# A vision tower on one core: the router pass moved into linear attention, the mixing matrix beside the last quad, the expert choice among the mixing quads

**Profiler page.** How to read it: one execution, slowest core, us unless ns; L and a number is a source line. 1 busy time by engine, 2 the same in 40 slices (tenths; PEclk the granted TensorE clock), 3 DMA queues, 4 the chain that set the end, 5 groups by cost and what they waited for, 6 DMA issues and landing times.

```text
span 5366.0 us, 145852 instructions
## 1 busy us (share of the span) xinstructions
PE 4636.3 (86%) x54254; PEld 3762.5 (70%) x54254; DVE 2879.7 (54%) x8133; ACT 1838.2 (34%) x4162; POOL 1547.0 (29%) x2206
## 2 busy tenths in 40 slices
PE   6989879897889969898798979899798978888698
PEld 6678757786677857787576856687577866766466
DVE  3446654565555654565545655466545655556432
ACT  1234333343324423244233433343333433344211
POOL 0123412342223411242123422234113322244244
PEclk8999979997899979998799979999799978999699
DMA  3001001010010001100010001010010100100233
GB/s 142 20 9 31 19 14 49 23 30 15 29 34 27 17 14 43 30 26 20 11 46 28 26 15 37 26 29 16 16 52 19 31 18 27 36 1 1 72 103 85
DMA packets 124659, 173.28 MB, mean 32 GB/s; under 512 B 6565, under 2 KB 116258, under 8 KB 122018
## 3 DMA queue, kind: packets, MB, share of 16 engines
q1 hardware_dynamic: 117794, 155.18, 9.6%
q0 software_dynamic: 6528, 13.51, 0.9%
HBM read 123.45 MB, written 45.23 MB: 31 GB/s over the span
## 4 chain that ended last, share of the span: by engine, by line
PE 57%; issue 21%; DVE 10%; POOL 7%; ACT 2%; DVEq 1%; DMA 1%; POOLq 0%; ACTq 0%; SPq 0%
PE PS L626 10%; PE PS L644 7%; PE PS L456 6%; PE PS L480 4%; PE PS L448 4%; PE PS L965 3%; POOL U L2023 2%; PE PS L975 2%; PE PS L846 2%; PE PS L802 2%; POOL qk L1984 2%; PE PS L828 2%; POOL U L2027 2%; PE PS L748 2%; DVE bns L1367 1%
## 5 line engine op out<-in xcount | busy, mean ns | idle before, releaser
L626 PE MATMUL PS<-xT,W 96*128 96x448 f32 x1344 | 564.7, 580 | 34.2 <-DVE U L1553 29.1
L1006 ACT ACTIVATE xT<-PS 96x448 f32<-96x448 f32 x560 | 288.8, 536 | 629.9 <-PE PS L448 624.0
L626 PEld LDWEIGHTS PS<-xT,W 96*128 96x128 f32 x1344 | 273.6, 206 | 294.6 <-issue 285.1
L1941 POOL TENSOR_TENSOR hc<-hc,W 112x768 f32 x112 | 202.7, 1809 | 893.0 <-DVE xh L1359 893.0
L480 PE MATMUL PS<-W,xs 128*112 128x192 f32 x2240 | 415.7, 336 | 45.0 <-issue 18.7
L644 PE MATMUL PS<-W,U 128*112 128x192 f32 x2688 | 450.2, 328 | 0.7 <-ACT U L1058 0.7
L1058 ACT ACTIVATE U<-PS,W 128x448 f32<-128x448 f32 x336 | 213.1, 634 | 660.3 <-PE PS L626 660.3
L644 PEld LDWEIGHTS PS<-W,U 128*112 128x112 f32 x2688 | 434.0, 177 | 3.5 <-ACT U L1058 1.8
L448 PE MATMUL PS<-W,xh 112*96 112x112 f32 x2240 | 346.4, 294 | 89.3 <-DVE xh L1359 76.0
L1722 DVE TENSOR_TENSOR U<-PS,cq 112x384 f32<-112x384 f32 x448 | 184.2, 453 | 441.2 <-PE PS L846 441.0
L1711 DVE TENSOR_TENSOR U<-PS,W 112x336 f32<-112x336 f32 x896 | 392.3, 500 | 43.0 <-PE PS L802 33.6
(11 more groups left out here) (288 smaller groups left out, 8809.5 us busy)
## 6 DMA issues: line engine op xcount, KB each, us to landing
xs<-xin SPq DMA_DIRECT2D x112, 560.0 KB, 4.1
U<-packed SPq DMA_DIRECT2D x16, 1440.0 KB, 6.2
rows<-h SPq DMA_DIRECT2D x56, 343.0 KB
out<-U SPq DMA_DIRECT2D x56, 336.0 KB, 2.9
W<-wi SPq DMA_DIRECT2D x16, 576.0 KB, 4.9
hc<-wo_e SPq DMA_DIRECT2D x16, 576.0 KB, 5.7
W<-packed SPq DMA_DIRECT2D x1, 5472.0 KB, 15.7
W<-packed SPq DMA_DIRECT2D x1, 3840.0 KB, 13.7
```

The costliest lines, as they stand in the source:

```text
L626: m = mm(PS[:, 2 + f % 4, 0:4 * T], halves["fc1"][:, k, f * 128:(f + 1) * 128], xT[:, k, :, :].rearrange("p c t -> p (c t)"), start=k == 0 ...
L1006: A(xT[:, :, 2 * p:2 * p + 2, :], bank(bk, DH, 4 * T).rearrange("p (k c t) -> p k c t", k=2, c=2), ACT.Copy).then_inc(S["xt_ready"], 1)
```

**Timings so far.**

| | before |
|---|---|
| median of 3 runs | 5355.01 us (5351.86 to 5359.9) |
| the profiled execution's own time | 5367.83 us |
| its span | 5366.0 us |
| PE busy | 4636.3 us (86%) |
| DVE busy | 2879.7 us (54%) |
| ACT busy | 1838.2 us (34%) |
| POOL busy | 1547.0 us (29%) |
| mean granted TensorE clock | 0.909 |
| chain that ended last | PE 57%, issue 21%, DVE 10%, POOL 7%, ACT 2% |

**Reference program.**

```python
h = _L0_tok_ref(x, W, b)                                   # 3x3 convolution, stride 2
h = h + _L0_attn_ref(_layernorm(h), ...)                   # q, k normed over tokens; d x d softmax per head
h = h + _L0_ffn_ref(_layernorm(h), ...)                    # gelu MLP; 6 class tokens by gated atoms
h = h + _L1_attn_ref(_layernorm(h), ...)                   # rope, three weighted cumulative k v sums
h = h + _L1_ffn_ref(_layernorm(h), ...)                    # the switch layer:
    var = mean(x ** 2);  normed = x * rsqrt(var + EPS) * ln_w
    probs = softmax(normed @ w_router);  expert_idx = argmax(probs)
    onehot = one_hot(expert_idx, E);  priority = cumsum(onehot, axis=1)
    keep = onehot * (priority <= CAP)                      # 64 places for each expert and image
    combined = dispatch(keep, wo @ relu(wi @ normed))
    return x + max(probs) * where(routed, combined, normed)
```

**Modification.** The pass over the quads for the router is gone. In attention, quad i carries the router work of quad i - 2: VectorE normalises it into `xh`, TensorE turns it into bank 6 and forms the logits directly with tokens on the partitions (before: experts on the partitions, and a turn back). The last two quads of the router follow the last quad of attention. The chain for the next image's mixing matrix is cut in pieces that stand between those steps. The expert choice comes after that chain, in pieces between the mixing quads; its last piece stands ahead of the feed-forward. ScalarE, not VectorE, normalises the mixing quads, with a bias `nbias0` that VectorE keeps in the convolution.

```diff
 # TensorE, attention
-                def carried(i, c, last):
+                def carried(i, c, last, routed=False):
...
+                    if routed and c < 2:
+                        pe.wait_ge(S["kt_out"], 4 * g + c + 3)
+                        turn_routed(i - 2, c)
+                    elif routed and c == 2:
+                        pe.wait_ge(S["qt_out"], 4 * g + 4)
+                        logits(i - 2)
...
                             if not last:
                                 pe.wait_ge(S["qt_out"], 4 * (b * NQ + i) + 4)
+                                if routed:
+                                    pe.wait_ge(S["lg_out"], b * NQ + i)
                                 turn_pair(i + 1, 0)
...
+                def turn_routed(n, p):
+                    g = b * NQ + n
+                    pe.wait_ge(S["rt_xh"], 2 * g + p + 1)
+                    for j in range(2):
+                        for k in range(2):
+                            t = tr(PS[0:DH, 6, (2 * k + j) * T:(2 * k + j + 1) * T],
+                                   xh[:, 2 * p + j, k * DH:(k + 1) * DH], ident[0:T, 0:T])
+                    t.then_inc(S["rt_turned"], 1)
+
+                def logits(n):
+                    g = b * NQ + n
+                    pe.wait_ge(S["rt_xt"], 2 * g + 2)
+                    for c in range(4):
+                        for k in range(2):
+                            m = mm(PS[0:T, 6, 4 * T + c * E:4 * T + (c + 1) * E], xT[:, k, c, :], halves["router"][:, k, 0:E],
+                                   start=k == 0, stop=k == 1)
+                    m.then_inc(S["lg_done"], 1)
...
 # TensorE, after attention (stage_i, its pass and the sums of the choice are gone)
+                pe.wait_ge(S["lg_out"], b * NQ + NQ - 1)
+                turn_routed(NQ - 2, 0)
+                pe.wait_ge(S["rt_xt"], 2 * (b * NQ + NQ - 2) + 1)
+                turn_routed(NQ - 2, 1)
+                logits(NQ - 2)
+                turn_outputs(NQ - 1, 0, last=True)
+                if more:
+                    chain_mirror(b + 1)
+                    chain_products(b + 1)
+                turn_outputs(NQ - 1, 1, last=True)
+                project_outputs(NQ - 1, 0, last=True)
+                if more:
+                    chain_logits(b + 1)
+                project_outputs(NQ - 1, 1, last=True)
+                pe.wait_ge(S["lg_out"], b * NQ + NQ)
+                turn_routed(NQ - 1, 0)
...
+                turn_routed(NQ - 1, 1)
+                if more:
+                    chain_projected(b + 1)
+                logits(NQ - 1)
+                if more:
+                    chain_mixing(b + 1)
 # ScalarE, attention quad
-                        if c == 0 and not last:
-                            normal(i + 1)
...
+                    state_out(i, 0)
+                    if not last and not routed:
+                        normal(i + 1)
+                    keys_turned(i, 2)
+                    if routed:
+                        routed_turned(i - 2, 0)
+                    queries_turned(i, 2)
...
+                    state_out(i, 1)
+                    if routed:
+                        x_out(i - 2)
+                    keys_turned(i, 3)
+                    if routed:
+                        routed_turned(i - 2, 1)
+                    queries_turned(i, 3)
+                    if routed and not last:
+                        normal(i + 1, behind=i - 2)
+                    state_out(i, 2)
+                    if routed:
+                        logits_kept(i - 2)
 # ScalarE, mixing
-                with act.Fori(0, NQ) as i:
-                    xt_out(b * (TPASS * NQ) + i)
+                def mixed(i):
+                    for p in range(2):
+                        pair_out(b * (TPASS * NQ) + i, p, p)
+                        first_normal(i + 1, p)
 # VectorE, mixing
-                two_ahead(lambda i: normalise(b * (TPASS * NQ) + i, i, 0, x=hc), mixed, last=first_normal)
+                    route_choice(after)
...
+                mixed(0, lambda: None)
+                if after is not None:
+                    route_prob(after)
+                mixed(1, lambda: None)
+                if after is not None:
+                    route_order(after)
+                with dve.Fori(2, NQ - 1) as i:
+                    mixed(i, lambda: None)
+                mixed(NQ - 1, first_normal)
```

More of the change, by code:

```diff
@@ L552, in front @@
                 pB.mark(m, "mix")
+            def front(b, after=None):
+                if after is None:
+                    chain_mirror(b)
+                    chain_products(b)
+                    chain_logits(b)
+                    chain_projected(b)
+                    chain_mixing(b)
                 pe.wait_ge(dB.sem, dB.value(b, "mix"))
@@ L565, in stage_c, with route_sums @@
                             turn(q + 1, p)
-                pipelined(pe, lambda: [turn(b * (TPASS * NQ), p) for p in range(2)],
-                          lambda i: stage_c(i, True), lambda i: stage_c(i, False))
+                def route_sums():
+                    pe.wait_ge(dR.sem, dR.value(after, "onehot"))
+                    flat = onehot[:, :, :].rearrange("p e c -> p (e c)")
+                    mm(bank(2, T, E * NC), tri, flat, start=True, stop=True)
+                    pR.mark(mm(bank(3, T, E * NC), ones[0:T, 0:T], flat, start=True, stop=True), "sums")
+                for p in range(2):
+                    turn(b * (TPASS * NQ), p)
+                stage_c(0, True)
+                if after is not None:
+                    route_sums()
+                with pe.Fori(1, NQ - 1) as i:
+                    stage_c(i, True)
+                stage_c(NQ - 1, False)
                 def class_turned():
@@ L653, in front @@
                 turn_next(-1)
+                if after is not None:
+                    pe.wait_ge(dR.sem, dR.value(after, "prio"))
+                    hold(pe)
                 fc1_of(0)
@@ L763, in turn_keys, with turn_queries @@
                     turn_part(c, 1, 6).then_inc(S["kt_done"], 1)
-                def turn_queries(i, c):
+                def turn_queries(i, c, routed=False):
                     g = b * NQ + i
-                    if c:
+                    if c and routed:
+                        pe.wait_ge(S["rt_xt"], 2 * (g - 2) + c - 1)
+                        hold(pe)
+                    elif c:
                         pe.wait_ge(S["kt_out"], 4 * g + c + 1)
@@ L856, in turn_pair, with stage_h @@
                     turn(q, p, first=6 - p)
-                def stage_h(i, first=False, last=False):
+                def stage_h(i, first=False, last=False, routed=False):
                     for c in range(3):
@@ L880, in stage_h @@
                             turn_keys(i, c + 1)
-                        carried(i, c - 1, last)
+                        carried(i, c - 1, last, routed)
                         if c < 3:
-                            turn_queries(i, c + 1)
+                            turn_queries(i, c + 1, routed)
                         else:
@@ L899, in back @@
                 stage_h(0, first=True)
[L900 to L936, removed]
+                stage_h(1)
@@ new lines, in back @@
+                with pe.Fori(2, NQ - 1) as i:
+                    stage_h(i, routed=True)
+                stage_h(NQ - 1, last=True, routed=True)
+                pe.wait_ge(S["lg_out"], b * NQ + NQ - 1)
[7 more added lines that the diff above has]
+                    chain_products(b + 1)
@@ L943, in _ @@
             back(nb - 1, more=False)
+            pe.wait_ge(dR.sem, dR.value(nb - 1, "onehot"))
+            flat = onehot[:, :, :].rearrange("p e c -> p (e c)")
+            mm(bank(2, T, E * NC), tri, flat, start=True, stop=True)
+            pR.mark(mm(bank(3, T, E * NC), ones[0:T, 0:T], flat, start=True, stop=True), "sums")
             with pe.Fori(0, NQ) as i:
@@ L1038, in front, with route_exp, first_normal @@
                 aB.mark(m, "exp")
-                with act.Fori(0, NQ) as i:
-                    xt_out(b * (TPASS * NQ) + i)
+            def route_exp(b):
+                act.wait_ge(dR.sem, dR.value(b, "shift"))
+                aR.mark(A(rtmp[:, :, :], rtmp[:, :, :], ACT.Exp), "exp")
+            def front(b, after=None):
+                if after is None:
+                    chain_norm(b)
+                    chain_exp(b)
+                def first_normal(i, p):
+                    q = b * (TPASS * NQ) + i
+                    act.wait_ge(S["turned"], 2 * q + p + 1)
+                    hold(act)
+                    for c in (2 * p, 2 * p + 1):
+                        m = A(xh[:, c, :], one(ch(hc, i, c)), ACT.Identity, scale=ch(rs[0], i, c),
+                              bias=ch(nbias0, i, c))
+                    m.then_inc(S["xh_ready"], 1)
+                act.wait_ge(dA.sem, dA.value(b * NQ + NQ - 1, "nbias"))
+                if after is not None:
+                    act.wait_ge(S["rt_turned"], 2 * NQ * b)
```

(210 more changed lines are left out.)

315 lines of the change are left out of this document (174 added, 141 removed).

**Effect.** Change in run time: -1.3%.

The kernel after takes 5286.27 us (5277.74 to 5289.21, 4 runs), the kernel before, on the same chip, 5356.55 us (5351.86 to 5359.9, 4 runs). The ratio is 0.9865, with a 95% interval of 0.985 to 0.9881: faster by 70 us, where 221 us had been forecast.

A forecast was written before the change was run, and what follows sets the result against it. The prediction took TensorE to bound the kernel inside linear attention, with nothing full between attention and the next image's mixing. It summed 5355 - 308 - 13 + 100 = 5134 us and predicted 5135 us, range 5055 to 5220 us.

The forecast's parts named there:

- 44 us off each of seven boundaries between images: Between attention and the next image's mixing: of 54.0 us, 44 us go, seven times, 308 us.
- 13 us off the last image: After the last image's attention: it keeps its expert choice and loses about 13 of the router pass's 18.5 us.
- a routed quad grows by 2.5 us; 40 of them make 100 us: In linear attention: transposes, router products and new waits lengthen each routed quad by 2.5 us, 100 us over 40.
- The router products: In a routed attention quad: eight router products, sized by the 0.97 us row, take some 0.7 us.
- The transposes: In a routed attention quad: eight transposes, 1.67 us at half clock, take about 0.83 us at full clock.
- About 1 us of waits: In a routed attention quad: sharing xh, xT and a PSUM bank with the next quad adds about 1 us.
- about 10 us left in the open: At the boundary: the last quad's router steps and the matrix chain's end stay unhidden, about 10 us.
- the mixing quads keep their length: In the mixing quads: length stays unchanged, as VectorE gives up the normalising and takes the expert choice.

**Why the prediction was wrong by 151 us.**

The change was forecast to save 221 us, by 44 us off each of seven boundaries between images, 13 us off the last image, and a price of 2.5 us for each of 40 routed attention quads. It saved 70 us. That the boundary shrinks and attention pays was right; the price in attention came out at nearly twice its size, the gain at the boundary at 85% of its size, and the waits in attention had another cause than the one named.

- **Main cause of the small gain: linear attention pays for what the boundary wins.** TensorE was full there (busy for 38.2 of 40 us before), and moving the router pass in made attention longer by 24.3 us in the first image (278.6 to 302.9 us), while the stretch from its end to the first mixing quad shrank by 36.9 us. Only about 12 us an image are left. Over eight images attention grows by 190 us, where 100 us had been forecast.
- **The step that failed most: "a routed quad grows by 2.5 us; 40 of them make 100 us".** The 40 quads grow by 200 us, 5.0 us each; the 16 quads that carry no router work give back 10 us. An undisturbed routed quad grows by 4.1 us. The rest lies above all in the first routed quad of each image, which grows by 7.3 us: in six of the first seven images TensorE stands still once in it for 1.4 to 1.9 us, with no release that the profile shows, and no run shows why; in four of the seven the ten convolution products behind the wait for VectorE took 3.4 to 3.5 us, against 1.88 us at full clock.
- **The router products in it were sized 0.8 us too low.** The transposes took 0.77 us, as forecast (0.83 us). The eight router products took 1.50 us, not 0.7 us: that size came from the old products, which held a router weight of 32 columns in the array, 0.97 us at half clock. The new ones hold the turned tokens, 112 columns, and stream only 16; scaled by the columns held, the same row gives an estimate of 0.97 x 112 / 32 / 2 = 1.7 us at full clock. That this work is paid in full is shown for quads at full clock: with 1.35 us of it left out such a quad became 1.34 us shorter, and the kernel took 5218.43 us.
- **About 1 us of waits was put down to `xh`, `xT` and a PSUM bank, shared by two quads; the one that the trace shows came from VectorE's order.** TensorE waited 1.56 us in a routed quad, since VectorE normalised the routed tokens before it added the second half of the projected outputs, for which the next convolution product waits. With these two swapped the kernel took 5245.66 us, 41 us less, and an undisturbed quad 0.65 us less, as 0.9 us of waiting came up further on. How much of the rest the shared buffers hold was not separated.
- **The boundary was right in kind: 36.9 us of the 44 us forecast.** The step "about 10 us left in the open" was short by 7 us in the first image, and by 46 us over the seven boundaries. The sixth router quad and the pieces of the chain stand ahead of the last outputs on TensorE, much of it at half clock (granted clock 0.73 over 671 to 690 us): the second half of the outputs is turned 15.4 us after attention's end (671.5 to 686.9 us), against 6.2 us before. With the chain put back ahead of mixing alone the kernel took 5380.96 us, so interleaving it is worth 95 us: it hides some 20 us of chain at each boundary, at the price of a router drain that is 6.6 us longer.
- **That the mixing quads keep their length held.** From the first turn to the feed-forward's first product they take 38.7 us with the choice among them, 38.4 us before without it. The first image, ahead of which no choice stands, shows the two parts: 33.3 us after, 38.4 us before. So the mixing quads alone became 5.1 us shorter, and the choice among them costs 5.4 us again. The last image was forecast to gain 13 us from the pass. From the end of attention to the end of the last router step it goes from 38.2 to 28.0 us, a gain of 10.2 us, and its attention takes 18.3 us more.

**What to carry to other kernels.**

Moving work from a half-empty stretch into one whose busiest engine is full saves only the difference of the two (here about 12 us of 37), so price the destination first, at the full length that each moved operation has in its new form. A product whose operands change places is another operation: take its time from a row with the same stationary columns. A step put into another engine's order has to be placed against what the full engine waits for next; a couple of microseconds ahead of the wrong line stop it (here 1.56 us in a quad).

**What the runs showed of the hardware that was not expected.**

- The eight router products leave 16 pairs of weight load and product in the trace, 1.50 us at a granted clock of 1.00, or 94 ns a pair, although each streams only 16 columns. The Trainium skill, "TensorE: Matmul & The Clock Gate", section "LDWEIGHTS (loading the stationary operand)", says that a weight load takes the columns divided by 1.2 in ns; for 112 columns that is an estimate of 93 ns, and this trace agrees at that clock. In the drain the same 16 pairs take 3.17 us, at 677.25 us, or 198 ns a pair, which that figure does not give.
- With 8 more products in the loop's body TensorE stood still for about 6 us at 12 of 21 jumps back to the head of the loop, where the kernel after shows about 0.3 us. In the same run the instruction queue moved 385 packets and 6.31 MB, against 276 packets and 4.52 MB. The Trainium skill, "Runtime: NRT & Kernel Launch", section "Instruction fetch mechanics", says that a taken branch to code that the engine no longer holds waits for that code; the gap and the packets agree, but no run here varied the loop's size alone.
- Of the 21 loop quads behind the first, in the first seven images, five in the kernel after run slowly right behind the wait of 1.5 us for VectorE's sum: ten convolution products took 2.71 us (granted clock 0.62 over 515.3 to 519.0 us), against 1.88 us in another quad behind the same wait at 1.00. With the wait taken away none of the 21 did, and with 1.35 us of TensorE work a quad left out and the wait still there ten did. A short wait in a full stretch can thus cost more than itself: such a quad takes some 1.6 us more.

```profile
515.29 2.71 PE L482 MATMUL PS<-W,xs 128*112 128x192 f32 x10 [1.55 <-DVE h L1499]
```
